# Routing in groups of 8, 3, 3 and 2 tiles, with second-layer weights loaded behind the first slots and the last expert summed half by half

## The edit

Routing uses four groups of 8, 3, 3 and 2 tiles, and the steps of each are placed anew in the loop over the tiles. GpSimd takes the powers ahead of the scatters of tiles 0, 4, 9 and 10. The loads of three of the four parts of the first expert's second-layer weights are issued after the load of its slots. ScalarE evicts the transposed rows of tile 14 ahead of the row of tile 15. TensorE runs products of the identity that nobody reads (keep_awake) in the last two iterations, behind the last counts and ahead of the first expert. The last expert's second layer does all 16 blocks for one half of the slots, and then for the other.

```diff
--- before.py
+++ after.py
@@ -119,7 +119,7 @@
     ROW = D + 4
     ACT_TILES = [j for j in range(T) if j not in DVE_TILES]
     ROW_LOADS = 4
-    GROUPS = (slice(0, 8), slice(8, 13), slice(13, T))
+    GROUPS = (slice(0, 8), slice(8, 11), slice(11, 14), slice(14, T))
     XB = 4
     NT, NM, NB = 11, 12, 4
     assert len(ACT_TILES) == NT
@@ -421,10 +421,6 @@
                 sp.wait_ge(row_ready, t + 1)
                 sp.dma_start(out[bass.ds(t * P, P), :], rows[:, bass.ds(t, 1), 0:D].rearrange("p o d -> p (o d)")).then_inc(x1_out, 16)
             in_pairs(sp, T, 2, T, store)
-            sp.wait_ge(heads_ready, T)
-            for c in range(WC - 1):
-                load_w2(0, c)
-
             def load_slots(e, k):
                 for c in range(CT):
                     wait(sp, y_out[c], 16 * (e - 1))
@@ -432,6 +428,9 @@
                     sp.dma_start(slot_rows[CT * k + c][:], slots_dram[bass.ds(e * C + c * P, P), :]).then_inc(slot_in[k], 16)
             sp.wait_ge(scattered, 16 * T)
             load_slots(0, 0)
+            sp.wait_ge(heads_ready, T)
+            for c in range(WC - 1):
+                load_w2(0, c)
             load_slots(1, 1)
 
             def refill(e, k, more=True):
@@ -484,13 +483,15 @@
             pool.wait_ge(rows_in[0], 16)
             pool.iota(rows[:].bitcast(I32)[:, :, D + 1], pattern=[[P, T]], base=0, channel_multiplier=1).then_inc(token_number, 1)
             pool.wait_ge(token_number, 1)
+            power_before = {0: 0, 4: 1, 9: 2, 10: 3}
             for t in range(T):
+                if t in power_before:
+                    later = power_before[t]
+                    pool.wait_ge(var_ready, later + 3)
+                    pool.tensor_tensor(newton[1][:, GROUPS[later]], newton[0][:, GROUPS[later]], half_power[:, GROUPS[later]],
+                                       ALU.pow).then_inc(dev_ready, 1)
                 for g, s in enumerate(GROUPS):
                     if t == s.start:
-                        for later in ((0,), (1, 2), ())[g]:
-                            pool.wait_ge(var_ready, later + 3)
-                            pool.tensor_tensor(newton[1][:, GROUPS[later]], newton[0][:, GROUPS[later]], half_power[:, GROUPS[later]],
-                                               ALU.pow).then_inc(dev_ready, 1)
                         pool.wait_ge(slots_ready, 2 * (g + 1))
                         pool.wait_ge(row_ready, s.stop)
                 pool.indirect_dma_start(slots_dram, bass.IndirectOffsetOnAxis(slot_i[:, t:t + 1], 0), rows[:, t, :], None,
@@ -635,16 +636,20 @@
                 exp(t)
                 if t + 2 < T:
                     headT_hi(t + 2)
+                if t == T - 1:
+                    rowT(t - 1)
                 row(t)
-                if t > 0:
+                if 0 < t < T - 1:
                     rowT(t - 1)
                 centre(t)
                 square(t)
                 if t == 10:
                     gap_exps(0)
-            gap_exps(1)
+                if t == 13:
+                    gap_exps(1)
             rowT(T - 1)
             gap_exps(2)
+            gap_exps(3)
 
             def turn_slots(e, k):
                 for c in range(CT):
@@ -994,6 +999,8 @@
                     rectified(t)
                 if t >= 2:
                     logit(t - 2)
+                if t == 14:
+                    gate(1)
                 if t < T:
                     residual(t)
                 if t + 2 < T:
@@ -1010,19 +1017,25 @@
                 if t == 11:
                     seat(0)
                     gate(0)
-                if t == 14:
+                if t == 12:
                     variances(1)
                     choose(1)
+                if t == 13:
+                    scale_gaps(1)
+                    seat(1)
+                if t == 14:
+                    variances(2)
                 if t == 15:
-                    scale_gaps(1)
+                    choose(2)
                 if t == 16:
-                    seat(1)
-                    gate(1)
-                    variances(2)
-            choose(2)
-            scale_gaps(2)
-            seat(2)
-            gate(2)
+                    scale_gaps(2)
+                    variances(3)
+                    seat(2)
+                    gate(2)
+            choose(3)
+            scale_gaps(3)
+            seat(3)
+            gate(3)
 
             def norm_slots(e, k):
                 dve.wait_ge(slot_in[k], (e // 2 + 1) * 16 * CT if isinstance(e, int) else (e - k) * 8 * CT + 16 * CT)
@@ -1284,13 +1297,22 @@
                     route(t - 2)
                 if t + 2 < T:
                     turn_heads(t + 2)
+                if t == T:
+                    keep_awake(0, 4)
                 if 1 <= t <= T:
                     turn_rows(t - 1)
+                if t == T - 1:
+                    keep_awake(0, 4)
                 if t == 10:
                     count(0)
-                if t == 15:
+                if t == 13:
                     count(1)
-            count(2)
+                if t == T:
+                    count(2)
+                    keep_awake(0, 2)
+            keep_awake(0, 6)
+            count(3)
+            keep_awake(0, 38)
 
             def turn_slots(e):
                 for c in range(CT):
@@ -1321,24 +1343,26 @@
                     ins.then_inc(h_product, 1)
                 if more:
                     turn_slots(e + 1)
-                for f in range(FT):
-                    w = f // FC
-                    if f % FC == 0:
-                        pe.wait_ge(w_ready, e * 2 * WC + WC + w + 1)
-                    if f % 2 == 0:
-                        pe.wait_ge(h_ready, e * GP + f // 2 + 1)
-                    for c in range(CT):
-                        if f == 0:
-                            wait(pe, y_ready, (e - 1) * CT + c + 1)
-                        s = slice(c * P, (c + 1) * P)
-                        ins = product(ps[:, 4 + c, :], h_hi[:, f, s], h_lo[:, f, s], w2_hi[w][:, f % FC, :], w2_lo[w][:, f % FC, :],
-                                      f == 0, f == FT - 1)
-                        if f == FT - 1:
-                            ins.then_inc(y_product, 1)
-                    if f % FC == FC - 1 and f < FT - 1:
-                        ins.then_inc(w2_used, 1)
+                for halves in ((range(CT),) if more else [(c,) for c in range(CT)]):
+                    for f in range(FT):
+                        w = f // FC
+                        if f % FC == 0:
+                            pe.wait_ge(w_ready, e * 2 * WC + WC + w + 1)
+                        if f % 2 == 0:
+                            pe.wait_ge(h_ready, e * GP + f // 2 + 1)
+                        for c in halves:
+                            if f == 0:
+                                wait(pe, y_ready, (e - 1) * CT + c + 1)
+                            s = slice(c * P, (c + 1) * P)
+                            ins = product(ps[:, 4 + c, :], h_hi[:, f, s], h_lo[:, f, s], w2_hi[w][:, f % FC, :], w2_lo[w][:, f % FC, :],
+                                          f == 0, f == FT - 1)
+                            if f == FT - 1:
+                                ins.then_inc(y_product, 1)
+                        if more and f % FC == FC - 1 and f < FT - 1:
+                            ins.then_inc(w2_used, 1)
             pe.wait_ge(slots_ready, 2 * len(GROUPS))
             turn_slots(0)
+            keep_awake(0, 4)
             expert(0, 0, True)
             expert(1, 1, True)
             with pe.Fori(1, E // 2 - 1) as i:
```

## The computation

```python
def gnn(x, adj, W_seq, a1, a2, W_out, b_out):
    seq = (x @ W_seq).reshape(N, H, DH)                # N 2048, H 16, DH 32
    scores = leaky_relu(s1[:, :, None] + s2[:, None, :], 0.2)   # s = seq . a1, seq . a2
    attn = softmax(scores + (1 - adj) * MASK_VAL)
    hidden = einsum('hij,jhd->ihd', attn, seq).reshape(N, 512) @ W_out + b_out
    return elu(hidden)

def ffn(x, router_w, w1, w2):                          # E 8, F 2048, C 256
    probs = softmax(x @ router_w)
    expert_idx = argmax(probs); gate = probs[expert_idx]
    pos = cumsum(onehot(expert_idx), axis=0)[expert_idx] - 1
    keep = pos < C
    expert_in[expert_idx, pos] = x * keep
    hidden = gelu(einsum('ecd,edf->ecf', expert_in, w1))
    expert_out = einsum('ecf,efd->ecd', hidden, w2)
    return expert_out[expert_idx, pos] * gate * keep

x = x + gnn(layernorm(x), adj, ...)
x = x + ffn(layernorm(x), ...)
```

## Baseline

| what | value |
|---|---|
| time, median of 3 | 952.18 us (951.84 to 955.78) |
| the profiled execution | 951.05 us, span 949.3 us |
| TensorE (PE) busy | 897.9 us, 95% |
| VectorE (DVE) busy | 748.0 us, 79% |
| ScalarE (ACT) busy | 715.5 us, 75% |
| GpSimd (POOL) busy | 41.6 us, 4% |
| the chain that ended last | PE 70%, ACT 18%, DVE 5%, issue 3%, DMA 2%, POOL 1% |

### One profiled run, no edit

How to read it: one execution, slowest core, us unless ns; L and a number is a source line. 1 busy time by engine, 2 the same in 40 slices (tenths; PEclk the granted TensorE clock), 3 DMA queues, 4 the chain that set the end, 5 groups by cost and what they waited for, 6 DMA issues and landing times.

```text
span 949.3 us, 23094 instructions
## 1 busy us (share of the span) xinstructions
PE 897.9 (95%) x9820; PEld 826.2 (87%) x9820; DVE 748.0 (79%) x1068; ACT 715.5 (75%) x722; POOL 41.6 (4%) x54
## 2 busy tenths in 40 slices
PE   5999799999999999999999938999999999999996
PEld 5999799999999999999978827888888888888885
DVE  5997899999999999998888838858676676768570
ACT  5896799999999999999768755756566574748470
POOL 0000000000000000000000340000000000000000
PEclk8999999999999999999999968999999999999998
DMA  8881711111111111111093373565657565657500
GB/s 283 305 298 51 268 46 46 47 46 48 46 46 47 46 46 56 43 74 70 2 368 131 123 256 131 178 221 179 233 185 246 179 219 177 230 184 245 180 22 14
DMA packets 54330, 133.28 MB, mean 140 GB/s; under 512 B 4018, under 2 KB 4018, under 8 KB 50144
## 3 DMA queue, kind: packets, MB, share of 16 engines
q1 hardware_dynamic: 51296, 124.22, 37.9%
q0 software_dynamic: 2560, 7.75, 2.1%
q10 hardware_dynamic: 384, 0.00, 0.0%
HBM read 115.66 MB, written 16.97 MB: 140 GB/s over the span
## 4 chain that ended last, share of the span: by engine, by line
PE 70%; ACT 18%; DVE 5%; issue 3%; DMA 2%; POOL 1%; SPq 0%; POOLq 0%; ACTq 0%; DVEq 0%
PE ps L1102 27%; ACT relu L583 17%; PE ps L1317 13%; PE ps L1192 12%; PE ps L1319 7%; PE ps L1177 3%; PE ps L1183 3%; PE ps L1097 2%; PE ps L1137 1%; DVE both L820 1%; PE ps L1249 1%; DMA wseq_sb<-in_L_gnn_W_seq_dram 1%; ACT both L575 1%; DVE mask L872 0%; DMA a_row<-s1T_dram 0%
## 5 line engine op out<-in xcount | busy, mean ns | idle before, releaser
L1192 PE MATMUL ps<-tables,mask 128*128 128x132 f16 x4096 | 353.2, 222 | 10.1 <-DVE ps L822 5.4
L583 ACT ACTIVATE relu<-a_row,steep_b 128x2048 fp8e4<-128x2048 f32 x176 | 334.8, 1990 | 5.4 <-DMA a_row<-s1T_dram 5.4
L1192 PEld LDWEIGHTS ps<-tables,mask 128*128 128x128 fp8e4 x4096 | 313.4, 98 | 12.3 <-issue 6.6
L1317 PE MATMUL ps<-xT,w_hi 128*128 128x512 f32 x512 | 181.6, 396 | 1.4 <-DVE xT L1042 1.4
L1177 PE MATMUL ps<-tables,adjT 128*128 128x132 f16 x1536 | 180.5, 223 | 0.0
L1036 DVE TENSOR_TENSOR w_lo<-w_raw,w_hi 128x2048 fp32r<-128x2048 f32 x64 | 144.6, 2290 | 43.9 <-ACT w_hi L630 35.1
L1177 PEld LDWEIGHTS ps<-tables,adjT 128*128 128x128 fp8e4 x1536 | 145.5, 98 | 0.0
L1319 PE MATMUL ps<-xT,w_lo 128*128 128x256 f32 x512 | 145.4, 284 | 0.0
L872 DVE TENSOR_TENSOR mask<-relu,adjT 128x512 int32<-128x512 int32 x176 | 119.3, 684 | 6.1 <-ACT relu L583 6.0
L630 ACT ACTIVATE w_hi<-w_raw 128x2048 fp32r<-128x2048 f32 x64 | 119.4, 1906 | 0.0
L1317 PEld LDWEIGHTS ps<-xT,w_hi 128*128 128x128 f32 x512 | 97.0, 189 | 24.3 <-DVE xT L1042 1.8
(11 more groups left out here) (173 smaller groups left out, 1235.1 us busy)
## 6 DMA issues: line engine op xcount, KB each, us to landing
w_raw<-in_L_ffn_w_dram SPq DMA_DIRECT2D x64, 1024.0 KB, 5.3
adj_in<-in_adj_dram SPq DMA_DIRECT2D x16, 1024.0 KB, 6.2
a_row<-s1T_dram SPq DMA_DIRECT2D x16, 1024.0 KB, 4.7
slots_dram<-slot_init SPq DMA_DIRECT2D x1, 4128.0 KB, 20.3
slot_rows<-slots_dram SPq DMA_DIRECT2D x16, 258.0 KB, 2.8
x_in<-in_x_dram SPq DMA_DIRECT2D x16, 256.0 KB, 6.3
rows<-in_x_dram SPq DMA_DIRECT2D x4, 1024.0 KB, 9.1
out_dram<-rows SPq DMA_DIRECT2D x16, 256.0 KB
```

The costliest lines, as they stand in the source:

```text
L583: act.activation(relus[n][:], a_row[k][:], ACT.Relu, scale=STEEP, bias=steep_b[:, h, j:j + 1], saturate=False).then_inc(relu_ready, 1)
L1192: return pe.matmul(node_ps[:, n, at0:at0 + 2 * VC], masks[(h * T + j) % NM][:, cols].bitcast(F8), tables[:, h % NB, j, :], start=first, st ...
L1317: pe.matmul(ps[:, bank, :], w1_hi[c][:, d, cols], xT[k][:, d, :, :].rearrange("p a c -> p (a c)"), start=(d == 0), stop=False, skip_group_ ...
```

## On the chip

New time over old: 0.993, so faster.

The changed kernel took 947.24 us (median of 6 runs, 944.72 to 949.65), the kernel before beside it 953.48 us: a ratio of 0.993, 95% interval 0.9912 to 0.9949; the medians are 6.2 us apart. The profiled execution took 949.65 us, the slowest of the six. They come from one profiled execution of each kernel.

A forecast was written before the change was run, and what follows sets the result against it. The prediction took the end of routing, eight token scatters one behind the other on GpSimd, to bound the kernel where the change acts. It summed 3.6 + 0.5 + 2.3 + 1.3 = 7.7 us to 944.5 us, range 941.5 to 948.5.

The forecast's parts named there:

- the order of the loads: End of routing: the three second-layer loads no longer share the DMA engines with the scatters, estimated at 0.5 us.
- The groups: End of routing: with four groups, tiles 8 to 13 leave earlier, putting the last scatter near 560.7, about 3.6 us sooner.
- the last power ahead of six scatters: GpSimd in routing: the last power, waited for ahead of tile 10, still holds six scatters until about 553 or 554.
- The warm start: TensorE at the first expert: dummy products keep the clock up, worth about half of 5.5 us, say 2.3 us.
- The 38 of them behind the last count: TensorE before the first expert: 38 dummy products take about 8.7 us, from near 558 to 567, just before the rows.
- The closing scatter: End of the last expert: its halves finish apart, so one of two closing scatters moves off the tail, 1.27 us.
- The strongest way to the other side: Before the first expert: clock falls, 38 dummies last some 17 us; with more VectorE work, time is near 954 us.

## Review

### Why the prediction was right, and where its sum was not

The forecast was 944.5 us, 941.5 to 948.5, faster; measured were 947.24 us against 953.48 us before. The direction and the size hold (forecast 7.7 us; measured 6.2, between the medians and by stages of the profiled executions alike), but the reasons carried other weights than the sum gave them.

**The main cause is the order of the loads, which the sum priced at 0.5 us.** With the three second-layer loads put ahead of the first slots again, and all else of the change kept, the time was 0.998 of the kernel before (interval 0.9965 to 0.9995) instead of 0.993 (0.9912 to 0.9949). Counted from the first scatter, the kernel went from 407.16 to 411.01 us: 3.85 us of the 6.17 are gone with that one move. The last scatter began just as early (25.50 us after the first) but landed 6.47 us after it began instead of 2.51. Three loads of 1,024 KB and the scatters beside them kept the DMA engines 97% busy. The Trainium skill says in "DMA: Bandwidth & Descriptors", section "Issuing engines are not separate DMA queues", that transfers started by different engines run on the same 16 DMA engines and interleave. The trace agrees, with a share of 0.98 over 552 to 566 us in the kernel before. Issued later, the loads cost the experts next to nothing: 364.75 us, against 364.61 with the loads ahead.

**The groups were priced at 3.6 us, as if an earlier last scatter were an earlier landing.** That step failed. In the kernel before, the moment at which GpSimd sends the last scatter did not bound the landing; the bytes in flight did: from the issue of the loads to the landing the DMA engines moved 5.2 MB at 312 GB/s. With the loads ahead and all else of the change kept, the old groups landed 32.45 us after the first scatter and the new ones 31.97: 0.5 us. That these are so close is in part chance. With the new groups only six scatters ran beside the loads, and the landing followed 15.14 us after the issue of the loads instead of 16.90; but the loads were issued 1.3 us later, as the stores of the rows ahead of them in SyncE's queue waited that much longer. With the loads behind, the landings came at 29.75 and 28.02: 1.7 us. So the new groups pay mainly because the loads moved, and the loads are worth 3.95 us of landing with the new groups, 2.7 us with the old. The two terms don't add up; read alone, each is wrong. The forecast of the scatters' own times was near: the last was put 3.6 us sooner and came 2.8 us sooner relative to the first, held, as forecast, by the last power ahead of six scatters. About 1.1 us of that came with the old groups too, from the other parts of the change, which were not all taken apart.

**The warm start was priced at 2.3 us and is worth 1.4 us.** Products that nobody reads were to keep TensorE's clock up until the slots came. The 38 of them behind the last count took 8.7 us, as forecast, but TensorE then idled 2.23 us until the slots came, and the transposes ran at half clock again, 1.2 of 2.4 GHz. Windows of the changed kernel around it (the three last numbers are the granted clock, the DMA share and GB/s; its first expert product began at 576.19 us):

```profile
569.00:571.00 2.00, 1.65 (x15) 1.46 (x14) 2.00 (x1) 0.57 (x1) 0.00 (x0) 1.00 0.58 148
571.00:573.00 2.00, 0.11 (x1) 0.14 (x2) 0.86 (x3) 0.00 (x0) 0.00 (x0) 0.99 0.99 253
573.00:575.00 2.00, 2.00 (x11) 2.00 (x10) 0.61 (x2) 0.79 (x2) 0.00 (x0) 0.50 0.97 355
575.00:577.00 2.00, 2.00 (x11) 1.91 (x11) 1.84 (x3) 0.41 (x1) 0.00 (x0) 0.66 1.03 401
```

In the kernel before, the first expert product began at 575.62 us:

```profile
576.00:578.00 2.00, 2.00 (x7) 1.71 (x7) 2.00 (x2) 0.00 (x0) 0.00 (x0) 0.50 0.00 0
578.00:580.00 2.00, 2.00 (x10) 1.67 (x10) 2.00 (x2) 0.00 (x0) 0.00 (x0) 0.74 0.00 0
```

What was gained came behind the transposes: four dummies fill the wait for the second half of the transposed slots, and the clock is back at full when the first expert product has hardly begun, where before five pairs of products ran at half. Without any dummy the experts took 366.21 us, with all 364.75, with these four alone 365.40. So the four give 0.8 us; whether the rest is owed to the 38 is open. Ahead of the expert the dummies gave another 0.45 us: without them the last scatter left that much later.

**The closing scatter was priced at 1.27 us and is worth 0.6 us.** The last expert's halves now finish apart, so that one of the two closing scatters leaves the tail. One place in GpSimd's row was saved, but a lone scatter shows GpSimd's start of 0.79 us after its wait, which the first of two had hidden. With the halves summed together again the tail, from the start of the last addition to the end, took 7.59 us instead of 6.96.

**The strongest way to the other side did not come.** It was that the clock falls ahead of the 38 dummies, which then last twice as long and hold the expert back. They ran at full clock and ended 2.23 us before the transposes. The added small work of VectorE did cost something: with the new groups the last power began 18.14 us after the first scatter, with the old ones and all else of the change kept 17.20. But six scatters stood behind it instead of eight, and the last began 1.7 us sooner all the same.

By stages: 4.21 us from the first scatter to the landing of the last, 1.39 in the experts and 0.58 in the tail, against 4.1, 2.3 and 1.3 forecast. That the first came out right was luck: of the landing the groups brought 0.5 to 1.7 us and the loads 2.7 to 3.95, where the forecast had 3.6 and 0.5.

### What to carry to other kernels

When a transfer's last issue is followed by a wait for its landing, look at the DMA share of that stretch before pricing an earlier issue: at 0.97 to 0.98 the landing here went by the bytes, and a last scatter that began 2.8 us earlier landed only 0.3 us earlier, beside loads that were issued 1.3 us later; first move what isn't urgent behind it. Two changes that meet at one wait are to be tried in all four combinations, since their gains need not add. Dummies for the clock paid here where they filled the last idle gap ahead of the real work: 0.8 us for four of them.

### What the runs showed of the hardware that was not expected

- A scatter of 128 rows landed 2.5 to 2.6 us after it began whether it was the last of six or of eight in a row, as long as the loads waited; with them beside it, 3.9 to 6.5 us. In that case the DMA engines moved 308 to 312 GB/s from the issue of the loads to the landing.
- GpSimd began an indirect DMA 0.79 us after the VectorE result it waited for, but 0.30 us after one of its own.
- TensorE's clock stood at half (0.50) for the transposes after 2.23 us of idleness that followed products without a gap at full clock from 556 us to 570.7 us.
